# Routing steps, sigmoids, GpSimd splits and one normed tile in other places of a two-pass macaron block

## What was changed

Several moves are made together. The low split of the shared weights goes from VectorE to GpSimd, as do the normed tiles of layer norm 1 (before: tiles 0 and 2 on VectorE, 1 and 3 on ScalarE). Of layer norm 2, tile 3 goes from ScalarE to VectorE. The first shared step stands after three experts, not two. Steps of `combine_weights(0)` and `combine_weights(3)` stand in other places, two constants are made earlier, the GpSimd splits of the second shared step of pass 1 and the addition `add_x1(0)` come later, the key weights are loaded after the last group of gate weights, and `expert(1, 10)` stands behind the time-mix projection.

```diff
-ACT_NORMS = {1: (1, 3), 2: (1, 3), 6: (1, 3), 7: (1, 3)}
+POOL_NORM = 1
+ACT_NORMS = {2: (1,), 6: (1, 3), 7: (1, 3)}
 # ring order
-    return (experts(0, 0, 2) + shared(0, 0) + experts(0, 2, 5) + shared(0, 1) + experts(0, 5, 10) + shared(1, 0)
+    return (experts(0, 0, 3) + shared(0, 0) + experts(0, 3, 5) + shared(0, 1) + experts(0, 5, 10) + shared(1, 0)
 # SyncE
-            sp.wait_ge(down_loaded, 16)
+            sp.wait_ge(gu_loaded[3], 16)
             sp.dma_start(key_stage, key_d).then_inc(key_loaded, 16)
 # GpSimd
+            def norm_all(q):
+                b = BLOCK_OF_LN[q]
+                for t in range(T):
+                    pool.wait_ge(rstd_ready, 2 * q + t // 2 + 1)
+                    g.tensor_scalar(normed[:, b, t, :], X[:, b, t, :], mv[:, q, t, 0:1], rstd[:, q, 0, t:t + 1],
+                                    ALU.subtract, ALU.mult).then_inc(pool_normed_ready, 1)
...
             load_gate_up(2)
+            pool.wait_ge(shared_hi_ready, 1)
+            g.tensor_tensor(shared_gu_lo[:].rearrange("p s k m -> p (s k m)"), shared_gu,
+                            shared_gu_hi[:].rearrange("p s k m -> p (s k m)").bitcast(f32),
+                            ALU.subtract).then_inc(shared_lo_ready, 1)
             load_gate_up(3)
             g.dma_start(expert_down[:, :, :], expert_down_d).then_inc(down_loaded, 16)
-            inv_std(1)
-            pool.wait_ge(comb_ready, 1)
+            inv_std(POOL_NORM)
...
             split_shared(0, 1)
+            for h in range(2):
+                residual_scalars(POOL_NORM, h)
+            pool.wait_ge(inner_ready, 4)
             split_key_weights(0)
             split_shared(1, 0)
-            split_shared(1, 1)
...
             pool.wait_ge(mixed_ready, 3 * KH)
+            split_shared(1, 1)
             split_value_weights(0)
...
             split_key_weights(3)
-            add_x1(0)
             inv_std(4)
...
             r_over_b(1)
+            pool.wait_ge(rwkv_ready, 2 * KH)
+            add_x1(0)
             inv_std(5)
 # ScalarE
-            experts(0, 0, 2)
+            experts(0, 0, 3)
...
-            experts(0, 2, 4)
+            experts(0, 3, 5)
             exp_logits(0)
             round_shared(0, 0)
-            expert(0, 4)
-            norm_tile(1, X, 1)
             shared(0, 1)
-            norm_tile(1, X, 3)
...
+            expert(0, 9)
             copy_comb(0)
-            expert(0, 9)
...
-            expert(1, 0)
+            experts(1, 0, 2)
             norm_tile(2, X1, 1)
-            expert(1, 1)
-            norm_tile(2, X1, 3)
 # VectorE
             norm(0, X)
+            (ident_bf and first_rel are made here, with their waits)
...
-            v.tensor_tensor(shared_gu_lo[:].rearrange("p s k m -> p (s k m)"), shared_gu, ...
-            split_actT(0)
-            experts(0, 0, 2)
+            split_actT(0, [0])
+            expert(0, 0)
+            split_actT(0, [1])
+            expert(0, 1)
             dve.wait_ge(x1_loaded, 16)
-            take_stats(1, X)
-            for h in range(2):
-                finish_half(1, h)
+            take_stats(1, X, (0, 1))
+            finish_half(1, 0)
+            expert(0, 2)
+            take_stats(1, X, (2, 3))
+            finish_half(1, 1)
             shared(0, 0)
-            expert(0, 2)
+            expert(0, 3)
             shift_logits(0)
-            expert(0, 3)
-            norm(1, X)
-            combine_weights(0, 0, 4)
             expert(0, 4)
-            (ident_bf made here)
-            combine_weights(0, 4, PARTS)
-            (first_rel made here)
+            combine_weights(0, 0, 6)
             shared(0, 1)
             expert(0, 5)
+            combine_weights(0, 6, 8)
             expert(0, 6)
             split_actT(1, [0])
             expert(0, 7)
+            combine_weights(0, 8, PARTS)
...
-            rwkv_part(0, [0])
-            expert(1, 8)
-            rwkv_part(0, [1])
-            experts(1, 9, EC)
+            rwkv_part(0)
+            experts(1, 8, 10)
             times_comb(1, 5, 8)
             add_time_mix(0, 0)
             add_time_mix(0, 1)
+            expert(1, 10)
...
             shift_logits(3)
+            combine_weights(3, 0, 4)
             shared(3, 1)
-            combine_weights(3, 0, PARTS)
+            combine_weights(3, 4, PARTS)
 # TensorE: the same order as the ring; spread_comb(0) after expert(0, 9);
 # expert(1, 10) after project_out(0)
```

More of the change, by code:

```diff
@@ L112, in dve_normed @@
 def dve_normed(q, t):
-    return T * q + t + 1 - act_normed(q, t)
+    return T * q + t + 1 - act_normed(q, t) - (T if q > POOL_NORM else 0)
 def offsets_made(q, h):
@@ L290, in macaron_kernel @@
         act_normed_ready = sem("act_normed_ready")
+        pool_normed_ready = sem("pool_normed_ready")
         half_residual_ready = sem("half_residual_ready")
@@ L371, in inv_std @@
                                     ALU.pow).then_inc(rstd_ready, 1)
-                    if q:
+                    if q > POOL_NORM:
                         residual_scalars(q, h)
-                if q == 0:
+                if q == POOL_NORM:
+                    norm_all(q)
+                if q < POOL_NORM:
                     for h in halves:
@@ L571, in half_residual @@
                     q = LN_OF_PASS[j]
-                    act.wait_ge(normed_ready, dve_normed(q, t))
+                    if q == POOL_NORM:
+                        act.wait_ge(pool_normed_ready, t + 1)
+                    else:
+                        act.wait_ge(normed_ready, dve_normed(q, t))
                     if q in ACT_NORMS:
@@ L1062, in _ @@
             norm(0, X)
+            dve.wait_ge(ident_loaded, 16)
+            v.tensor_copy(ident_bf[:, :], ident[:, :]).then_inc(consts_ready, 1)
+            dve.wait_ge(vec_loaded, 16)
+            v.tensor_scalar(first_rel[:, :], vec[:, FIRST, :], -NO_HISTORY, None, ALU.add).then_inc(consts_ready, 1)
             dve.wait_ge(transposed, KH)
@@ L1066, in _ @@
             v.tensor_copy(shared_gu_hi[:].rearrange("p s k m -> p (s k m)"), shared_gu).then_inc(shared_hi_ready, 1)
[L1067 to L1070, removed]
-            split_actT(0)
-            experts(0, 0, 2)
-            dve.wait_ge(x1_loaded, 16)
-            take_stats(1, X)
-            for h in range(2):
-                finish_half(1, h)
+            split_actT(0, [0])
+            expert(0, 0)
+            split_actT(0, [1])
+            expert(0, 1)
+            dve.wait_ge(x1_loaded, 16)
+            take_stats(1, X, (0, 1))
[3 more added lines that the diff above has]
+            finish_half(1, 1)
             shared(0, 0)
-            expert(0, 2)
+            expert(0, 3)
             shift_logits(0)
-            expert(0, 3)
-            norm(1, X)
-            combine_weights(0, 0, 4)
             expert(0, 4)
-            dve.wait_ge(ident_loaded, 16)
-            v.tensor_copy(ident_bf[:, :], ident[:, :]).then_inc(consts_ready, 1)
-            combine_weights(0, 4, PARTS)
-            dve.wait_ge(vec_loaded, 16)
-            v.tensor_scalar(first_rel[:, :], vec[:, FIRST, :], -NO_HISTORY, None, ALU.add).then_inc(consts_ready, 1)
+            combine_weights(0, 0, 6)
             shared(0, 1)
             expert(0, 5)
+            combine_weights(0, 6, 8)
             expert(0, 6)
@@ L1257, in transpose_ln @@
                     for t in range(T):
-                        if k == 0:
+                        if k == 0 and q == POOL_NORM:
+                            pe.wait_ge(pool_normed_ready, t + 1)
+                        elif k == 0:
                             pe.wait_ge(normed_ready, dve_normed(q, t))
@@ L1443, in _ @@
             transpose_ln(0)
-            experts(0, 0, 2)
+            experts(0, 0, 3)
             pe.wait_ge(shared_lo_ready, 1)
             shared(0, 0)
-            expert(0, 2)
+            expert(0, 3)
             transpose_logits(0)
-            experts(0, 3, 5)
+            expert(0, 4)
             shared(0, 1)
@@ L1452, in _ @@
             transpose_ln(1)
-            experts(0, 7, 9)
+            experts(0, 7, 10)
             pe.wait_ge(consts_ready, 4)
             spread_comb(0)
-            expert(0, 9)
             shared(1, 0)
@@ L1472, in _ @@
             rkv(2, 0)
-            experts(1, 8, EC)
+            experts(1, 8, 10)
             project_out(0)
+            expert(1, 10)
             down_shared(1)
```

## What the kernel has to compute

```python
x = x + 0.5 * ffn(layernorm(x))          # passes j = 0, 1: batches 0, 1
x = x + rwkv(layernorm(x))
x = x + 0.5 * ffn(layernorm(x))          # passes j = 2, 3

def ffn(x):
    shared = (sigmoid(x @ sg.T) * (x @ su.T)) @ sd.T                # f32
    comb = top2(softmax(x @ router.T))                              # 8 experts
    he = sigmoid(bf16(x) @ wg.T) * (bf16(x) @ wu.T)                 # 8 * 176 = 11 chunks of 128
    return x + shared + sum_e comb_e * (he_e @ wd_e.T)

def rwkv(x):
    h = layernorm(x); hh = shift(h)
    k, v, r = (mix(h, hh) @ W.T for W in (Wk, Wv, Wr))
    x = x + sigmoid(r) * wkv(k, v) @ Wo.T
    h = layernorm(x); hh = shift(h)
    return x + sigmoid(mix(h, hh) @ Wcr.T) * (silu(mix(h, hh) @ Wkey.T) @ Wval.T)
```

## Where the time went without the edit

| | before |
|---|---|
| time, median of 3 (lowest, highest) | 200.89 us (200.86, 201.22) |
| profiled execution: its time, its span | 200.97 us, 199.2 us |
| TensorE busy | 185.5 us (93%) |
| VectorE busy | 155.5 us (78%) |
| ScalarE busy | 113.8 us (57%) |
| GpSimd busy | 62.7 us (31%) |
| chain that ended last | PE 53%, DVE 27%, issue 10%, ACT 6% |

### One profiled run, no edit

How to read it: one execution, slowest core, us unless ns; L and a number is a source line. 1 busy time by engine, 2 the same in 40 slices (tenths; PEclk the granted TensorE clock), 3 DMA queues, 4 the chain that set the end, 5 groups by cost and what they waited for, 6 DMA issues and landing times.

```text
span 199.2 us, 3057 instructions
## 1 busy us (share of the span) xinstructions
PE 185.5 (93%) x1014; PEld 129.0 (65%) x1014; DVE 155.5 (78%) x370; ACT 113.8 (57%) x201; POOL 62.7 (31%) x91
## 2 busy tenths in 40 slices
PE   7869799989899998989999999999999998989994
PEld 2335448844343897879447898898988446874393
DVE  2798987998949989999545999475867996778943
ACT  2348688748598504459365362347965786666500
POOL 3815446262056330740441110545005910031000
DMA  5999780000000000000000000000000000002003
GB/s 159 303 241 194 244 337 3 2 0 3 0 0 0 2 5 0 0 0 0 3 0 0 0 0 3 2 0 2 3 0 0 0 0 0 3 18 89 0 3 105
DMA packets 4351, 8.59 MB, mean 43 GB/s; under 512 B 496, under 2 KB 2672, under 8 KB 4080
## 3 DMA queue, kind: packets, MB, share of 16 engines
q1 hardware_dynamic: 3328, 6.16, 8.6%
q0 software_dynamic: 720, 2.16, 5.7%
q10 hardware_dynamic: 288, 0.08, 0.2%
HBM read 9.51 MB, written 1.05 MB: 53 GB/s over the span
## 4 chain that ended last, share of the span: by engine, by line
PE 53%; DVE 27%; issue 10%; ACT 6%; DMA 2%; POOL 0%; DVEq 0%
PE bank L1295 12%; PE bank L1368 11%; PE bank L1308 8%; PE bank L1425 7%; PE bank L1353 4%; PE bank L1379 4%; DVE mixed L901 3%; PE bank L1262 3%; PE bank L1339 2%; DVE stats L808 2%; DVE inner L901 2%; PE bank L1391 2%; DMA X<-in_x 2%; DVE mixed L916 2%; ACT sig_bf L601 1%
## 5 line engine op out<-in xcount | busy, mean ns | idle before, releaser
L1308 PE MATMUL bank<-actT_bf,expert_gu 128*128 128x512 bf16 x176 | 42.8, 380 | 3.5 <-DVE e_inv L909 1.5
L601 ACT ACTIVATE sig_bf<-bank 128x512 bf16<-128x512 f32 x44 | 26.0, 596 | 12.0 <-PE bank L1308 8.5
L1308 PEld LDWEIGHTS bank<-actT_bf,expert_gu 128*128 128x128 bf16 x176 | 15.5, 98 | 26.5 <-DVE inner L901 4.5
L370 POOL TENSOR_TENSOR rstd<-var_eps,minus_half 128x2 f32<-128x2 f32 x16 | 12.4, 773 | 28.2 <-DVE var_eps L825 26.4
L1425 PE MATMUL bank<-val_hi,silu_hi 128*128 128x256 f32 x64 | 18.5, 289 | 0.5 <-DVE silu_lo L1029 0.5
L1425 PE MATMUL bank<-val_lo,silu_hi 128*128 128x256 f32 x64 | 18.1, 283 | 0.0
L1425 PE MATMUL bank<-val_hi,silu_lo 128*128 128x256 f32 x64 | 18.1, 283 | 0.0
L901 DVE TENSOR_TENSOR inner<-sig_bf,bank 128x512 bf16<-128x512 bf16 x22 | 14.8, 682 | 3.2 <-ACT sig_bf L601 3.2
L901 DVE TENSOR_TENSOR mixed<-sig_bf,bank 128x512 bf16<-128x512 bf16 x22 | 14.8, 682 | 1.9 <-ACT sig_bf L601 1.8
L1020 DVE TENSOR_TENSOR inner<-inner,bank 128x512 f32<-128x512 f32 x16 | 10.3, 682 | 6.0 <-ACT inner L667 6.0
L667 ACT ACTIVATE inner<-bank 128x512 f32<-128x512 f32 x16 | 9.0, 598 | 10.2 <-PE bank L1295 8.6
(11 more groups left out here) (129 smaller groups left out, 434.2 us busy)
## 6 DMA issues: line engine op xcount, KB each, us to landing
expert_gu<-in_expert_gu POOLq DMA_DIRECT2D x3, 384.0 KB, 7.2
X<-in_key SPq DMA_DIRECT2D x1, 1024.0 KB, 5.1
val_stage<-in_val SPq DMA_DIRECT2D x1, 1024.0 KB, 7.6
result<-X SPq DMA_DIRECT2D x3, 256.0 KB, 2.2
expert_down<-in_expert_down POOLq DMA_DIRECT2D x1, 704.0 KB, 10.1
X<-in_x SPq DMA_DIRECT2D x2, 256.0 KB, 3.5
X<-in_x SPq DMA_DIRECT2D x1, 512.0 KB, 8.1
kv_w<-in_rkv SPq DMA_DIRECT2D x1, 512.0 KB, 5.9
```

Source lines behind the costliest of these rows:

```text
L370: g.tensor_tensor(rstd[:, q, 0, tiles], var_eps[:, q, 0, tiles], minus_half[:, tiles], ALU.pow).then_inc(rstd_ready, 1)
L601: a(sig_bf[:, n % 2, :], ring_bank(n, 0)[:, :], ACT.Sigmoid).then_inc(act_read_ring, 1)
L1308: last = mm(ring_bank(n, side)[:, :], expert_gu[:, c, side, k, :], actT_bf[:, j % 2, k, :], start=(k == 0), stop=(k == KH - 1))
```

## Timing with the edit

The edit saved 1.3% of the run time.

The changed kernel takes 198.32 us (four runs, 198.2 to 198.79) against 200.91 us before: 2.6 us less, ratio 0.9872, 95% interval 0.9853 to 0.9892. The forecast was 197.0 us with a range of 195.0 to 199.4.

What follows compares the result with a forecast made beforehand. TensorE bounds the kernel where it can run on, elsewhere VectorE handing it operands and freeing ring banks. Gains of 2.1 + 0.5 + 1.1 + 0.5 = 4.2 us, less 0.3 us, gave 197.0 us, range 195.0 to 199.4.

Steps and rivals of the forecast that it cites:

- The start: First pass: relieving VectorE and filling TensorE's gaps should save 2.1 us, 0.9 in the first gap and 1.2 in the second.
- the small gain at 36 us: Routing weights' product, 0.97 us against its twin's 0.19 beside a GpSimd split that moves away; only some 0.3 us counts.
- The two forecast gaps of TensorE: TensorE's waits at the start: 1.66 us before the first shared product, 1.26 us behind the second shared step's late product.
- has room there: At the start, GpSimd was said to have room for a split of estimated 1.9 us and four normed tiles.
- taken off 0.3 us: Deduction from the 4.2 us sum, because the four GpSimd normed tiles would hold up small routing steps.
- The GpSimd addition at 82 us: It stretches a 128x2 VectorE instruction to 2.25 us; TensorE stands still 1.3 us up to 94.7 us, so moving it gains 1.1.
- The routing steps near the end: Four steps fill VectorE's hole from 172.7 to 173.6 us, shortening the chain through the combine weights by about 0.5 us.
- Both time-mix products ahead of an expert: Putting both time-mix products before an expert was to give some 0.2 us.
- The feared loss: GpSimd delivers low weights and second block's normed tiles late, TensorE waits 3 us for each: 202.5 us; slower had chance 0.06.

Runs made afterwards that it cites:

- The moves of the first pass alone: The changed kernel with the later GpSimd addition, the late routing steps and the move of expert(1, 10) undone: 199.59 us, ratio 0.9932.
- The two late moves alone: The kernel before with the GpSimd addition behind the second time-mix product and four last-pass routing steps ahead of its second shared step: 199.52 us, ratio 0.9934.

## Review

### Why the prediction was right in its direction and 1.3 us too low

**The main cause.** The kernel went from 200.91 to 198.32 us because waits of TensorE on VectorE were taken away in three places. The moves of the first pass alone gave 1.3 us (199.59 us). The two late moves alone gave 1.4 us (199.52 us): by the chain 0.75 us for the GpSimd addition that had held up VectorE at 82 us, and 0.66 us for the routing steps in the last pass. The two sum to 2.7 us. Several moves were not tried by themselves, among them the normed tiles of layer norm 1 on GpSimd, tile 3 of layer norm 2 on VectorE, the later load of the key weights and the later GpSimd split of the second pass.

**The start, forecast at 2.1 us, was mis-sized: it gave about 1.3 us, the small gain at 36 us included.** The mechanism was right. With the low split back on VectorE the kernel takes 199.38 us, with the third expert behind the shared step again (and a ScalarE sigmoid behind two roundings with it) 199.7 us; so each alone takes most of the first pass's gain away, and their prices, 1.0 and 1.2 us, do not add up to its 1.3 us. The two forecast gaps of TensorE, ahead of the first shared product and behind the second shared step, closed by 1.09 us (1.66 to 0.57) and by the whole 1.26 us, and at the transposes of the second batch the lead was 2.52 us. By the second pass's first shared product it was down to 1.17 us. The step that failed is the one that put the last routing steps later and the extra work on GpSimd at no price but a few slowed small steps, since GpSimd "has room there". GpSimd's four normed tiles took 4.87 us and were followed from 21.24 us by three splits, almost without a break, up to 25.23 us. The last routing step, the 128x512 product that makes the combine weights, now fell beside the third split and took 1.42 us in place of 0.69 us, just where TensorE needed it. TensorE then waited 0.69 us for the combine weights and 0.81 us for a bank behind them, where before one wait of 0.31 us stood. Before, a wait for the combine weights had kept GpSimd's splits behind that product (GpSimd stood 4.41 us for it); the change took this wait out, and the forecast gave it no price. When GpSimd was made to wait for the combine weights before that split, the product took 0.68 us, the 0.69 us wait was gone, and the kernel took 197.67 us, 0.65 us less. So of the 0.8 us missing in this stretch 0.65 us were this collision; the 0.81 us wait stayed as it was, and no run took it away. The forecast had taken off 0.3 us because GpSimd's normed tiles would hold up small routing steps. They did not: the two steps that ran beside them took 0.19 and 0.26 us, against 0.19 and 0.18 us before. The allowance was for the wrong steps and too small.

**The routing weights' product at 36 us**, forecast at 0.3 us, fell on VectorE from 0.97 to 0.19 us, as forecast, since the GpSimd split beside it had moved. Its worth was not measured by itself.

**The GpSimd addition at 82 us, forecast at 1.1 us, gave 0.75 us by its move to a later place.** The 128x2 VectorE instruction beside it went from 2.25 to 0.17 us, but only TensorE's waits in that stretch could be won. The forecast took them to be 1.3 us; between 82 and 94.7 us the trace names one wait, of 0.51 us, ahead of the first value product at 87.57 us. (The 1.3 us come out if a wait of 0.76 us at 50.2 us, ahead of the first block's projection, is added; that it was counted so is a guess.) The wait cost more than the 0.51 us shown, because matmuls that need not wait overlap. From the last key product to the second value product TensorE took 1.10 us from start to start before (86.66 to 87.76 us) and 0.35 us with the two late moves (86.53 to 86.88 us): the whole 0.75 us.

**The routing steps near the end, forecast at 0.5 us, gave 0.66 us.** They filled the hole that was named. TensorE's wait of 0.63 us for the combine weights, at 177.5 us before, is gone.

**Both time-mix products ahead of an expert, forecast at a gain of 0.2 us, gave none.** In the trace the stretch from the block's later projections to the shared down product takes 13.70 us with the move and 13.43 us without it. Before, half of the last expert (one of its two products) ran ahead of the wait for VectorE; with the move TensorE stands for 0.56 us ahead of the output projection with that expert still to come. The time (198.27 us without the move, 198.32 us with it) cannot tell so small a loss.

**The feared loss did not come.** The forecast's way to a slower kernel was that GpSimd delivers the low weights and the second batch's normed tiles late. It delivered the low weights at 12.28 us, ahead of the shared product at 13.01 us, and its last normed tile at 21.28 us, ahead of the transposes at 21.60 us.

### What to carry to other kernels

Work moved to a slower engine is paid for not only by its own duration, but also by what then runs beside the other engine: after the move, look where the receiving engine is busy without a break, and whether an instruction that another engine waits for falls into that stretch. One semaphore wait that lets the needed instruction go first can be worth a quarter of a whole rearrangement (0.65 us against 2.6 us here); so before such a wait is taken out, ask what it kept apart. And price a removed stall by the idle time of the bounding engine in that very stretch, not by the length of the stall: 2.08 us off a VectorE instruction bought 0.75 us. That idle time is best read from start to start of the engine's instructions, since the wait that the profile shows leaves out the overlap that is lost (0.51 us shown, 0.75 us gained).

### What the runs showed of the hardware

A normed tile of 128x256 takes GpSimd 1.23 us on average over four and VectorE about 0.41 us, while GpSimd's subtraction of two operands of 128x512, twice the size, takes 1.27 us. So the scaled subtraction costs GpSimd nearly twice as much per element as the plain one (4.8 ns against 2.5 ns per column, from these durations).

VectorE and GpSimd held each other up for certain instructions only. SBUF is the on-chip memory outside the PSUM banks. The combine weights' product, with both inputs in SBUF, stretched from 0.69 to 1.42 us and ended 0.54 us after the GpSimd split beside it; the split of the activations, with one input in a PSUM bank, took its usual 0.69 us at 23.14 us in the middle of another GpSimd split. A 128x2 instruction with one tensor input, in SBUF, took 2.25 us beside the GpSimd addition and 0.17 us without it. It also went the other way: in the kernel in which GpSimd waits for the combine weights, a 128x2 step on GpSimd took 1.11 us beside a VectorE product of 128x2048 that had started 0.15 us earlier, where the four such steps in the first 60 us of the changed kernel took 0.26 us on average.

The Trainium skill, page "SBUF — State Buffer", section "Who interferes with whom", says that a VectorE instruction with two inputs in SBUF contends with a GpSimd instruction that reads SBUF, that one with at most one such input does not unless it runs in a mode that uses both ports, and that the one that was issued first makes the other wait. The 1.42, 0.69 and 1.11 us above agree; the 2.25 us do if that instruction ran in such a mode, which no run here shows. Beside GpSimd's normed tiles, whose instruction reads one tensor and two per-partition values from SBUF, the traces do not agree: two routing steps with both inputs in SBUF, which started more than 2 us into that stretch of 4.87 us, took 0.19 and 0.26 us, and were not held up for the rest of a tile of 1.23 us. Why the normed tiles let them pass and the splits do not stays open.
